# A fused recurrent and FP4 layer: h of the last projection read in heads and tails, four buffers for the turned h

**Profiler page.** One profiled execution on the slowest core, in us unless ns is written; L12 is line 12 of the kernel. 1 busy time (PEld: TensorE's weight loads), 2 busy tenths in 40 slices (PEclk: granted clock), 3 DMA queues, 4 the chain that ended last, 5 costly groups with the idle time before them and its releaser, 6 DMA issues.

```text
span 951.7 us, 11026 instructions; the slowest of 8 cores (936.9 to 951.7 us)
## 1 busy us (share of the span) xinstructions
PE 709.7 (75%) x3266; PEld 323.8 (34%) x3266; DVE 810.7 (85%) x656; ACT 639.4 (67%) x559; POOL 265.3 (28%) x263
## 2 busy tenths in 40 slices
PE   0000468677887760999999999999999893579998
PEld 0000123233333220385444444444443341234443
DVE  5899998889989898999999999999999996483442
ACT  6986987797787975587787877777777752431111
POOL 3752011222112120013443434444444430111210
PEclk9999989789988885999999999999999997799999
DMA  9994467332133078695576768686868889989993
GB/s 203 184 252 135 125 116 150 34 34 21 13 34 33 1 229 168 182 264 135 163 194 166 207 164 210 166 188 163 198 173 248 208 225 220 275 194 285 313 287 109
DMA packets 215738, 158.63 MB, mean 167 GB/s; under 512 B 179824, under 2 KB 180592, under 8 KB 215680
## 3 DMA queue, kind: packets, MB, share of 16 engines
q1 hardware_dynamic: 178736, 110.39, 48.8%
q0 software_dynamic: 34640, 36.80, 17.2%
q10 hardware_dynamic: 2304, 10.75, 3.5%
HBM read 92.37 MB, written 36.70 MB: 136 GB/s over the span
## 4 chain that ended last, share of the span: by engine, by line
DVE 44%; issue 19%; ACT 14%; PE 11%; DMA 8%; SPq 3%; DVEq 1%; ACTq 0%; POOLq 0%
DVE QO L1203 12%; DVE AM L1181 11%; PE P L1240 10%; DVE RA L1193 5%; DMA xt<-x 3%; DVE At L691 2%; DVE kmax L360 2%; ACT BE L629 2%; ACT BE L627 2%; ACT BE L631 2%; DVE Bt L671 2%; ACT RG L619 2%; DMA hqT_d<-HT 2%; DMA XB<-wd 1%; DVE SA L1187 1%
## 5 line engine op out<-in xcount | busy, mean ns | idle before, releaser
L1067 PE MATMUL P<-wT,xqT 128*128 128x512 bf16 (+1 forms) x1536 | 306.5, 361 | 11.2 <-ACT sE L1113 6.6
L1067 PEld LDWEIGHTS P<-wT,xqT 128*128 128x128 bf16 x1536 | 149.4, 98 | 168.1 <-issue 16.8
L569 PE MATMUL P<-mix_k,wk 128*128 128x512 bf16 x256 | 73.1, 456 | 152.0 <-DVE mix_k L477 109.2
L1240 PE MATMUL P<-wdT,hqT 128*128 128x512 bf16 x704 | 159.4, 390 | 33.0 <-DMA hqT<-hqT_d 18.3
L1089 ACT ACTIVATE XB<-XB,big 128x2048 f32<-128x2048 uint16 (+2 forms) x56 | 110.5, 1973 | 80.8 <-DVE XB L1195 55.7
L1181 DVE TENSOR_REDUCE AM<-XB 128x128 f32<-128x2048 f32 (+2 forms) x56 | 125.5, 2242 | 10.9 <-DMA XB<-wd 10.9
L1203 DVE SCALAR_TENSOR_TENSOR QO<-QU,SA 128x2048 bf16<-128x2048 bf16 (+2 forms) x56 | 125.9, 2247 | 9.1 <-ACT QU L1094 9.1
L1195 DVE SCALAR_TENSOR_TENSOR XB<-XB,RA 128x2048 f32<-128x2048 f32 (+2 forms) x56 | 126.2, 2254 | 5.8
L1094 ACT ACTIVATE QU<-XB,nbig 128x2048 uint16<-128x2048 f32 (+2 forms) x56 | 110.4, 1972 | 8.2
L1006 POOL TENSOR_TENSOR XB<-GS,sE 128x768 f32<-128x768 f32 x44 | 79.9, 1815 | 120.1 <-DVE QO L1203 120.1
L1240 PEld LDWEIGHTS P<-wdT,hqT 128*128 128x128 bf16 x704 | 70.0, 100 | 122.4 <-issue 44.5
(11 more groups left out here) (121 smaller groups left out, 903.8 us busy)
## 6 DMA issues: line engine op xcount, KB each, us to landing
XB<-wg SPq DMA_DIRECT2D x22, 512.0 KB, 4.0
XB<-wu SPq DMA_DIRECT2D x22, 512.0 KB, 4.2
hqT_d<-HT POOLq DMA_DIRECT2D x44, 256.0 KB, 2.9
xt<-x SPq DMA_DIRECT2D x16, 512.0 KB, 9.5
s_d<-sR POOLq DMA_DIRECT2D x16, 512.0 KB, 6.1
XB<-wd SPq DMA_DIRECT2D x16, 512.0 KB, 4.6
xL<-x SPq DMA_DIRECT2D x32, 256.0 KB, 8.5
sL<-s_d POOLq DMA_DIRECT2D x32, 256.0 KB, 7.4
```

The lines of the kernel that those rows point to most:

```text
L569: last = pe.matmul(ps[:, p_off + 512 * q:p_off + 512 * (q + 1)], wch[w][c % 2][:, 128 * j:128 * (j + 1)], mix[w][:, S * j + t_off + 512 * ...
L1067: last = pe.matmul(ps[:, 1024 * g + w * a:1024 * g + w * (a + 1)], xqT[:, D * (ti + a) + 128 * j:D * (ti + a) + 128 * (j + 1)], wT[n % 3][ ...
L1240: last = pe.matmul(bank(k), hqT[i][:, 128 * n:128 * (n + 1)], wdT[:, D * n + HF * q:D * n + HF * (q + 1)], start=(n == 0), stop=(n == NNC ...
```

**Timings so far.**

- median of 3 runs: 948.68 us (945.33 to 985.83)
- profiled execution: 952.78 us, span 951.7 us on core 1
- busy shares of the span: VectorE 85%, TensorE 75%, ScalarE 67%, GpSimd 28%
- one job of 2048 columns, VectorE (means): maxima 2242 ns, reciprocal 939, scaling 2254, products 2247
- steps of the down projection: 704 matmuls, from 755.7 us on
- DMA_TRANSPOSE wdT<-QO from 752 to 870 us: 17, median 6.6 us to landing

**Reference program.**

```python
def fp4_quant_dequant(x):            # blocks of 16 along the last axis
    scale = jnp.maximum(jnp.max(jnp.abs(xb), axis=-1, keepdims=True) / 6.0, 1e-12)
    idx = jnp.searchsorted(_MID, jnp.abs(xb / scale))
    return (_GRID[idx] * jnp.sign(xn) * scale).reshape(shape)
...
xn = _layernorm(x)                   # x: (8, 2048, 1024)
s = recurrent_attention(xn)          # ends in normed @ W_o.T
# feed-forward: xq = fp4(xn); gate, up with fp4(w_gate), fp4(w_up), each (2816, 1024)
h = jax.nn.silu(gate) * y            # (2048, 2816)
f = fp4_linear(h, w_down)            # fp4(h) @ fp4(w_down).T, w_down (1024, 2816)
return x + s * jax.nn.silu(f)
```

**Modification.** Units 36 to 38 are turned straight into the tails of `hqT[0..5]`, as two transposes each, with no store and no read back. `HT` has four buffers; units 39 to 43 use buffers 2, 3, 1, 0, 2. Tiles 6 to 15 are now read in two parts: heads (which need no unit above 35) on ScalarE's queue, 6 and 7 before the rounds of unit 42, then one or two before the rounds of each of the first three jobs after the last unit, 13 to 15 after all rounds; tails on GpSimd's queue behind the last store of h. SyncE's first four loads of x move one job later.

```diff
+    nc.sbuf_base = base0 + NNC * D * 2
+    HT += [sb(f"HT{b}", [128, 1024], BF16) for b in range(2, 4)]
...
+    IN_PLACE = (36, 37, 38)
+    ht_of = {u: u % 2 if u < 39 else (2, 3, 1, 0, 2)[u - 39] for u in range(NU)}
...
+    HA = (0, 0, 1, 1, 2, 2, 3, 3, 4, 5, 5, 6, 6, 7, 7, 7)
...
     def load_head(eng, i):
         stored(eng, 28 + i // 2)
-        eng.dma_start(hqT[i][:, 0:NA], hqT_d.ap()[i, :, 0:NA]).then_inc(hA_in[i], 16)
+        eng.dma_start(hqT[i][:, 0:NA], hqT_d.ap()[i, :, 0:NA]).then_inc(hA_in[HA[i]], 16)
 
     def load_tail(eng, i):
         stored(eng, 36 + i // 2)
-        eng.dma_start(hqT[i][:, NA:NF], hqT_d.ap()[i, :, NA:NF]).then_inc(hB_in[i], 16)
-
-    def load_whole(eng, i):
-        stored(eng, 36 + i // 2)
-        eng.dma_start(hqT[i][:, :], hqT_d.ap()[i, :, :]).then_inc(hA_in[i], 16)
+        eng.dma_start(hqT[i][:, NA:NF], hqT_d.ap()[i, :, NA:NF]).then_inc(hB_in[i // 2], 16)
...
+    HEADS = {NUJ + 0: (8,), NUJ + 1: (9, 10), NUJ + 2: (11, 12)}
...  (SyncE, store of a job)
+                elif part[1] in IN_PLACE:
+                    u = part[1]
+                    for a in range(2):
+                        i = 2 * (u - 36) + a
...
+                        sp.dma_start(hqT[i][:, NA:NF].rearrange("p (m t) -> p m t", m=4),
+                                     src[:, 512 * a:512 * (a + 1)], transpose=True).then_inc(q_out[q % 3], 16)
                 else:
                     u = part[1]
-                    if u >= 2:
-                        sp.wait_ge(hqT_out[u % 2], 16 * (u // 2))
-                    sp.dma_start(HT[u % 2][:, :].rearrange("p (m t) -> p m t", m=8), src,
+                    if stores_before(u):
+                        sp.wait_ge(hqT_out[ht_of[u]], 16 * stores_before(u))
...
-            if NUJ - 4 <= q < NUJ - 1:
-                u = q - NUJ + 4 + 36
-                for i in (2 * (u - 36), 2 * (u - 36) + 1):
-                    load_tail(sp, i)
-            if q == NUJ - 1:
+            if q == NUJ:
                 sp.wait_ge(gateup_done, NU)
-                for k in range(NSX):
+                for k in range(4):
                     x_load(k)
...  (GpSimd)
         for u in range(NU - 3, NU):
             store_h(u)
+        for i in range(6, 13):
+            load_tail(pool, i)
...
+        pool.wait_ge(rounded, NJ)
+        for i in (13, 14, 15):
+            load_tail(pool, i)
...  (ScalarE)
             if u == NU - 2:
-                act.wait_ge(gateup_done, NU)
-                load_whole(act, 6)
-                load_whole(act, 7)
-            if u == NU - 1:
-                act.wait_ge(hp_ready, 2 * NU)
-                load_whole(act, 8)
-                load_whole(act, 9)
+                for i in (6, 7):
+                    act.wait_ge(gateup_done, NU)
+                    load_head(act, i)
...
-            if q == NUJ:
-                load_whole(act, 10)
-                load_whole(act, 11)
-            if q == NUJ + 1:
-                load_whole(act, 12)
+            for i in HEADS.get(q, ()):
+                act.wait_ge(hp_ready, 2 * NU)
+                load_head(act, i)
...  (TensorE)
-                pe.wait_ge(hA_in[i], 16)
+                pe.wait_ge(hA_in[HA[i]], 16 * HA.count(HA[i]))
             if n1 == NNC and i < 6:
-                pe.wait_ge(hB_in[i], 16)
+                landed(pe, q_of_unit[36 + i // 2])
+            elif n1 == NNC:
+                pe.wait_ge(hB_in[i // 2], 32)
```

More of the change, by code:

```diff
@@ L754, in build_nc @@
     QO = [sb(f"QO{b}", [128, 2048], BF16) for b in range(3)]
+    end_qo = nc.sbuf_base
     HT = [sb(f"HT{b}", [128, 1024], BF16) for b in range(2)]
@@ L763, in build_nc @@
     assert nc.sbuf_base <= end_m
+    nc.sbuf_base = base0 + NNC * D * 2
+    HT += [sb(f"HT{b}", [128, 1024], BF16) for b in range(2, 4)]
+    assert nc.sbuf_base <= base_xb
     nc.sbuf_base = base_y
@@ L811, in build_nc, with stores_before @@
     sums_before = {u: SLOTS[slot_of[("u", u)] - 1] for u in range(NU) if SLOTS[slot_of[("u", u)] - 1][0] == "s"}
+    IN_PLACE = (36, 37, 38)
+    ht_of = {u: u % 2 if u < 39 else (2, 3, 1, 0, 2)[u - 39] for u in range(NU)}
+    def stores_before(u):
+        return len([v for v in range(u) if ht_of[v] == ht_of[u] and v not in IN_PLACE])
     def outs(q):
-        return sum(16 * len(JOBS[i]) for i in range(q % 3, q + 1, 3))
+        return sum(16 * (len(JOBS[i]) + (JOBS[i][0][0] == "h" and JOBS[i][0][1] in IN_PLACE))
+                   for i in range(q % 3, q + 1, 3))
     def landed(eng, q):
@@ L839, in build_nc @@
     q_out = [sem(f"q_out{b}") for b in range(3)]
-    hqT_out = [sem(f"hqT_out{b}") for b in range(2)]
+    hqT_out = [sem(f"hqT_out{b}") for b in range(4)]
     HF = D // 2
@@ L846, in build_nc @@
     nc.sbuf_base = base_xq
-    sL = [sb(f"sL{b}", [128, HF]) for b in range(NSX)]
-    xL = [sb(f"xL{b}", [128, HF]) for b in range(NSX)]
+    sL = [sb(f"sL{b}", [128, HF]) for b in range(4)]
+    xL = [sb(f"xL{b}", [128, HF]) for b in range(4)]
     FS = [sb(f"FS{b}", [128, HF]) for b in range(NFS)]
@@ L862, in build_nc @@
     assert nc.sbuf_base <= end_xb
-    hA_in = [sem(f"hA_in{b}") for b in range(NT)]
-    hB_in = [sem(f"hB_in{b}") for b in range(6)]
+    HA = (0, 0, 1, 1, 2, 2, 3, 3, 4, 5, 5, 6, 6, 7, 7, 7)
+    hA_in = [sem(f"hA_in{b}") for b in range(8)]
+    hB_in = {i: sem(f"hB_in{i}") for i in range(3, NT // 2)}
     s_in = [sem(f"s_in{b}") for b in range(NSX)]
@@ L877, in stored @@
     def stored(eng, v):
-        for k in (v - 1, v):
-            eng.wait_ge(hqT_out[k % 2], 16 * (k // 2 + 1))
+        for k in (v - 1, v) if v < 36 else (v,):
+            eng.wait_ge(hqT_out[ht_of[k]], 16 * (stores_before(k) + 1))
     def load_head(eng, i):
         stored(eng, 28 + i // 2)
-        eng.dma_start(hqT[i][:, 0:NA], hqT_d.ap()[i, :, 0:NA]).then_inc(hA_in[i], 16)
+        eng.dma_start(hqT[i][:, 0:NA], hqT_d.ap()[i, :, 0:NA]).then_inc(hA_in[HA[i]], 16)
     def load_tail(eng, i):
         stored(eng, 36 + i // 2)
-        eng.dma_start(hqT[i][:, NA:NF], hqT_d.ap()[i, :, NA:NF]).then_inc(hB_in[i], 16)
-    def load_whole(eng, i):
-        stored(eng, 36 + i // 2)
-        eng.dma_start(hqT[i][:, :], hqT_d.ap()[i, :, :]).then_inc(hA_in[i], 16)
+        eng.dma_start(hqT[i][:, NA:NF], hqT_d.ap()[i, :, NA:NF]).then_inc(hB_in[i // 2], 16)
     def x_load(k):
@@ L952, in store @@
                                  transpose=True).then_inc(q_out[q % 3], 16)
+                elif part[1] in IN_PLACE:
+                    u = part[1]
+                    for a in range(2):
+                        i = 2 * (u - 36) + a
+                        if i == 5:
+                            for b in range(2):
+                                sp.wait_ge(s_out[b], 16 * (NT // 2))
+                        else:
+                            sp.wait_ge(gateup_done, last_unit[4] + 1)
+                        sp.dma_start(hqT[i][:, NA:NF].rearrange("p (m t) -> p m t", m=4),
+                                     src[:, 512 * a:512 * (a + 1)], transpose=True).then_inc(q_out[q % 3], 16)
                 else:
                     u = part[1]
-                    if u >= 2:
-                        sp.wait_ge(hqT_out[u % 2], 16 * (u // 2))
-                    sp.dma_start(HT[u % 2][:, :].rearrange("p (m t) -> p m t", m=8), src,
+                    if stores_before(u):
+                        sp.wait_ge(hqT_out[ht_of[u]], 16 * stores_before(u))
+                    if ht_of[u] >= 2:
+                        sp.wait_ge(s_done, NT // 2)
+                    sp.dma_start(HT[ht_of[u]][:, :].rearrange("p (m t) -> p m t", m=8), src,
                                  transpose=True).then_inc(q_out[q % 3], 16)
@@ L1012, in pool_G @@
                 s_stores(sums_before[u + 2][1])
-            if u >= 3:
+            if u >= 3 and u - 3 not in IN_PLACE:
                 store_h(u - 3)
@@ L1016, in pool_G @@
             store_h(u)
+        for i in range(6, 13):
+            load_tail(pool, i)
         for b in range(2):
             pool.wait_ge(s_out[b], 16 * (NT // 2))
-        pool.wait_ge(gateup_done, NU)
         for k in range(NSX):
             s_load(k)
+        pool.wait_ge(rounded, NJ)
+        for i in (13, 14, 15):
+            load_tail(pool, i)
         for k in range(NSX, NSTEP):
@@ L1030, in store_h @@
         pool.dma_start(hqT_d.ap()[ti:ti + nt, :, c0:c0 + w].rearrange("a p n -> p a n"),
-                       HT[u % 2][:, :].rearrange("p (a n) -> p a n", a=nt)).then_inc(hqT_out[u % 2], 16)
+                       HT[ht_of[u]][:, :].rearrange("p (a n) -> p a n", a=nt)).then_inc(hqT_out[ht_of[u]], 16)
     def slot_free(k):
@@ L1152, in act_G @@
         for i in (13, 14, 15):
-            load_whole(act, i)
+            load_head(act, i)
         for k in range(k, NSTEP):
```

**Effect.** Run time went up by 0.72%.

The changed kernel takes 956.18 us (median; 952.99 to 1027.17 over 7 runs) against 948.68 us. The ratio is 1.0072, with a 95% interval of 1.0039 to 1.0104: slower by 0.7%, where 940 us was forecast. Disturbed runs, such as the one of 1027 us, are left out of the ratios and of the means over runs.

A forecast was written before the change was run, and what follows sets the result against it. The prediction took the start of TensorE's last 418 matmuls, waiting for tile 13 behind ScalarE's late chain, as the bound: 948.7 - 9 = about 940 us, 929 to 949 in 8 of 10 cases.

The forecast's parts named there:

- The sum: Whole kernel: 948.7 us less 9 us gained gives about 940 us.
- what bounds the slowest core: TensorE's last 418 matmuls: from 855.2 us, 92.0 us without a gap, then 4.5 us; the change is worth the earlier start.
- ScalarE's waits: Ahead of three jobs ScalarE stood 8.0, 11.6 and 5.4 us behind whole loads in its queue; all would vanish.
- I let half of the 17 us come back: Loads in full DMA engines: half of ScalarE's saved waits returns as later landings, leaving about 9 us.
- the 17 us: ScalarE's 25.0 us of waits less about 8 us that are VectorE's own pace per job.
- 9 us gained: Start of TensorE's last stretch: comes about 9 us earlier, after later landings take half of the 17 us.
- tile 13 near 846 us: Start of TensorE's last stretch: tile 13 begins near 846 us, about 9 us earlier than 855.2 us.
- step 8 near 819: Down projection: step 8 moves from 824.3 to near 819 us; five tiles of 25.6 us in all end at 845 us.
- The way named for a slower kernel: Tails of 6 and 7 land after 830 us, step 8 slips 6 us: about 955 us; no chance of its own given.

**Why the prediction was wrong.**

**The main cause.** The kernel became slower by 0.7% because TensorE starts step 12 of the down projection 7.3 us later (849.0 against 841.7 us on the mean core of the profiled executions), and nothing came forward to pay for it. Two gates lead to nearly the same moment. The first is the tails of tiles 6 and 7: they are now read behind the last store of h and land at 823.8 us, so that step 8 begins at 828.7 us instead of 820.5 and steps 8 to 11 end at 847.9. The second is a tie: step 12 waits until the tails of tiles 12 and 13 are both there, and tile 13 can be read only after ScalarE's last rounding pass; this adds 1.1 us (1.0 in a second profiled execution). Before, each tile had a semaphore of its own, and step 12 waited for nothing.

That the tie is enough by itself is shown by the kernel before with this one wait put in: slower by 0.55% (954.8 us against 949.31; 5.5 us on the mean core), where the whole change cost 7.8 us on the mean core on the same chip. The late tails keep nearly all of the loss without that tie: in the changed kernel with step 12 untied 7.2 us were still lost (948.6 us on the mean core against 941.3); six of eight cores ran without a gap from the last blocks of tile 6 to the end, and two stood 2.4 and 3.9 us ahead of step 13. With the tails read early and the tie left, 8.0 us were lost (950.2 against 942.2, on another chip).

**The sum, redone from the traces.** In the profiled executions, on the mean core, step 13 begins at 847.7 us before; 418 matmuls (90.8 us) and 4.6 us of ending give the measured 943.0. After, step 12 begins at 849.0 us; 440 matmuls (95.4 us) and 4.6 us give 949.0. The slowest core of the kernel before, from which the forecast was made, was one of only three that waited for tile 13; the other five reached step 13 when it had landed, and their end hung on the start of step 8.

**Right: what bounds the slowest core, and that ScalarE's waits go.** The forecast said that the start of TensorE's last stretch counts, which holds for the slowest core in both traces, and that ScalarE's waits in its own queue would vanish. They did: 19.5 us of them on the mean core before, 0.5 us after.

**Wrong: "I let half of the 17 us come back", so 9 us gained.** The 17 us were idle time of ScalarE and not delay of the chain. (They were sized too high, too: of 25.0 us the forecast left 8 us for VectorE's pace, and after the change ScalarE still stands 4.0 us ahead of each of the three jobs, 12.1 us in all.) On the slowest core of the kernel before they held VectorE, which sets the pace of the jobs, for 9.1 us, and on the mean core for 2.0. And nothing was gained: the last rounding pass ended at the same time (issue of the read behind it 840.4 us before, 841.8 us after). The last load of w_down was issued on core 1 at 822.2 us instead of 832.6, but VectorE could only take it up at 838.3 us, against 839.7 before. VectorE's waits for w_down grew from 10.1 to 14.2 us on the mean core. The change puts seven tails right ahead of this load; four loads of x and four of s, which the kernel before had issued at much the same time (from 814.3 and 818.9 us on core 1, now from 817.1 and 817.3), now run beside it, as it is issued earlier. With x and s moved behind it, in the changed kernel with step 12 untied and the tails read early, the rounding pass ended 6.7 us earlier, and the heads of tiles 13 to 15 then took 3 to 4 us longer to land: the wait moved from one transfer to the next. The mean core won 3.1 us by it, the slowest none.

The Trainium skill, "DMA: Bandwidth & Descriptors", section "Issuing engines are not separate DMA queues", says that DMAs started by different engines run on the same 16 DMA engines and interleave. The 8.1 us instead of 4.8 for the first head, with x and s beside it on two other queues, agree with that.

**Wrong: tile 13 near 846 us, with step 8 near 819.** This assumed that step 8 comes 5 us earlier than the 824.3 us of the slowest core before, that steps 8 to 12 are done when tile 13 lands, and that step 13 waits for tile 13 alone. On the slowest core of the changed kernel step 8 began at 834.1 us and step 13 at 860.1; on the mean core at 828.7 and 854.0, against 820.5 and 847.7 before. The diff also changed both waits: `hA_in[HA[i]]` for three heads and `hB_in[i // 2]` with 32. These steps turned the sign: with the gain alone missing, the sum would have said no change; the late step 8 and the ties are what made the kernel slower. The ties lay in plain sight in the diff, in lines that read like bookkeeping.

The same page of the Trainium skill, section "Why a DMA increments its semaphore by 16 and not by 1", says that only the full count means that all data landed and that a lower value doesn't tell which bytes are there. So a kernel that shares one semaphore among three reads has to wait for all three, as this one does; the 5.8 us between the first and the last landing (4.8 and 10.6 us behind the issue, in the changed kernel with step 12 untied and the tails read early) are what this can cost.

**The way named for a slower kernel did come.** The forecast gave as its strongest rival that the tails of 6 and 7 land after 830 us behind the last store, that TensorE restarts at a low clock, and that step 8 slips by 6 us, for about 955 us. On the slowest core they were issued from 813.5 us on, at a DMA share of 1.19, the second took 14.8 us to land, at 828.9 us, and TensorE had been idle for 36.1 us; the granted clock was 0.50 for the next 5.1 us, and step 8 slipped by 9.8 us. What the rival lacked is that two more gates stand right behind this one. With the tails read early and step 12 still tied, step 8 began at 816.1 us, and all cores stood 5 to 10 us at step 12. With both undone, the kernel still took 957.29 us, 0.95% over the one before (948.2 us on the mean core, 6.9 us over it, against 948.6 with step 12 untied alone): then the three heads hold step 13. On the slowest core of that kernel head 13 had landed at 849.7 us and tail 13 at 852.3, and TensorE started at 855.8 us, behind head 15.

**Open.** A kernel with a semaphore for each of the heads 13, 14 and 15 wasn't tried, so the third tie is read from landings and starts and not from a time. In the kernel with both other gates undone step 13 begins about 10.8 us behind the issue of head 13; that head is there after 4.8 us, and tail 13 after 6.9, so the estimate of what the tie costs is 3.9 us on the mean core. Of the 6.9 us lost there, about 3 would then stay unexplained. Four buffers and the turning in place had no run of their own either; nothing shows that they cost time, and nothing excludes it.

**What to carry to other kernels.**

Where a diff merges semaphores, ask for each wait: which transfer ends it now, and when can that one start. Ask the same where a read moves behind a store in another queue. With several gates close together, as here, removing the one with the longest idle time brings nothing while the others stay. Before an engine's idle time is counted as gain, look how long its successor waited for it: here 25.0 us on ScalarE were 9.1 us on VectorE. When an engine is freed of waits next to full DMA engines, look for the load that its successor will wait for; mean core spans over many runs show what the slowest core's time hides.

**What was not expected of the hardware.**

In these traces a busy DMA share says little about the rate. On core 1 the stretch from 800 to 820 us shows a share of 1.13 at 227 GB/s before and 1.19 at 176 GB/s after. In one execution of the kernel with x and s moved, two cores moved 199 and 304 GB/s in 16 us, both at a share of 1.08, and their heads of h took 17.8 and 6.8 us to land (medians of three). The mix of transfers was not quite the same: the faster core also had stores of the result in flight, and far more packets under 512 B (5331 against 1375). What makes such phases was not found.

After its long gaps TensorE restarted at half the clock here. On core 3 of the changed kernel with step 12 untied and the tails read early, the windows around its restart at 855.8 us show a granted clock of 0.50, 1.2 of 2.4 GHz, for the first 13 matmuls; it had been idle for 16.8 us.

```profile
850.00:856.00 6.00, 0.24 (x1) 0.14 (x2) 0.20 (x1) 0.00 (x0) 0.00 (x0) 0.50 1.00 314
856.00:861.00 5.00, 5.00 (x13) 1.76 (x12) 0.50 (x1) 0.00 (x0) 0.54 (x1) 0.50 1.11 306
```
